# Two stacked recurrences on eight cores: a bias moved from TensorE to ScalarE, and the first nine slots arranged anew

### What does this kernel compute?

```python
def L0(h_t, z, W, b, alpha):
    Wh, Wz = W[:, :D], W[:, D:]
    def step(h, z_t):
        gate = sigmoid(h @ Wh.T + z_t @ Wz.T + b)
        h_new = tanh(h * (1.0 - alpha) + gate * z_t)
        return (h_new, h_new)
    ...
def L1(x, h0, Wx, Wh, b):
    xw = x @ Wx + b
    def step(prev_h, xw_t):
        next_h = tanh(xw_t + prev_h @ Wh)
        return (next_h, next_h)
    ...
x = x + L0(cond, x, W0, b0, alpha)
x = x + L1(x, cond, Wx, Wh, b1)
```

### What was edited?

Layer 1's bias product is left out for chunks below step 120, and the bias is given to ScalarE's tanh as a bias operand. That operand is one value for each partition, so the tanh of 128x64 becomes four of 128x16. The ring of layer 1's states grows from 4 to 16 steps, and ScalarE's waits on `x1_made` and `out_made` are dropped. ScalarE's rounding of input pieces moves from the slot's beginning: between sigmoid and tanh up to slot 7, behind the layer 0 rounding from slot 8. In slots 0 to 8 the cuts of weights, the cuts of input pieces, the steps to the second layer's scales and the filler products are dealt out differently; `CUTS_AHEAD` run behind the gates, `CUTS` behind the layer 0 cut. VectorE's wait on `leaked_made` moves up behind the first sum, and its wait on `x_paired` stays in slot 0 alone. In the scales, `find_cap` and `find_bits` are the two halves of the loop of `find_scales`.

```diff
+RING = 4, 16
...
-CUTS = ((), (), (0,), (2,), (4, 5), (6, 8), (10,), (12, 14, 15))
-POOL_CUTS = ((), (), (1,), (3,), (7,), (9,), (11,), (13,))
+CUTS_AHEAD = {7: (12,), 8: (15,)}
+CUTS = {2: (0,), 3: (2,), 4: (4,), 5: (6,), 6: (8, 10), 7: (13, 14)}
+POOL_CUTS = {2: 1, 3: 3, 4: 5, 5: 7, 6: 9, 7: 11}
+
+
+CHUNK_2_AT = {2: 0, 4: 1, 5: 2, 7: 3}
 
 RESCALE = (24, 32)
 
 SECOND_FROM = 5
 
-FILL = (0, 1, 2, 0, 1, 1, 1, 1)
+FILL = (0, 1, 2, 0, 2, 2, 2, 2)
...
+        h = [sb(f"h{layer}", [P, RING[layer], K, B]) for layer in range(2)]
...
+            if at < CHUNK[0]:
+                first = [(0, 2 * CHUNK[0] // PIECE + CHUNK_2_AT[at])] if at in CHUNK_2_AT else []
+                return first + ([(1, at - SECOND_FROM)] if at >= SECOND_FROM else [])
             if at % 2 == 0:
                 chunk = at // CHUNK[0] + 2
-                first = [(0, chunk * CHUNK[0] // PIECE + at % CHUNK[0] // PIECE)] if chunk < N0 else []
-                return first + ([(1, 1)] if at == SECOND_FROM + 1 else [])
-            if at == SECOND_FROM:
-                return [(1, 0)]
-            return [(1, (at - 3) // 2)] if SECOND_FROM < at <= T + 1 else []
+                return [(0, chunk * CHUNK[0] // PIECE + at % CHUNK[0] // PIECE)] if chunk < N0 else []
+            return [(1, (at - 3) // 2)] if at <= T + 1 else []
...
-                if ks[0] == 0:
+                bias_here = layer == 0 or c * CHUNK[1] >= ALONE
+                if ks[0] == 0 and bias_here:
                     nc.tensor.matmul(acc[:, 0], b_stat[layer][:, cols],
                                      scale_row[layer][epoch_of(c * CHUNK[layer])][:, :CHUNK[layer] * B],
                                      start=first, stop=False, skip_group_check=True)
                 for k in ks:
                     nc.tensor.matmul(acc, w_hi[layer][W_IN][:, k, cols], x_parts[:, :, :, k, :],
-                                     start=False, stop=False, skip_group_check=True)
+                                     start=first and k == 0 and not bias_here, stop=False, skip_group_check=True)
...
             load_x_scale(0, 0)
             load_unscale(0, 0)
             for at, t, u, lots in slots():
-                for piece in pieces_of(at):
-                    round_piece(*piece)
+                if t is None:
+                    for piece in pieces_of(at):
+                        round_piece(*piece)
                 if t is not None:
                     if t == 0:
                         act.wait_ge(gate_cleared, 2)
                         act.wait_ge(z_made[0], nth(0, t, n))
                         nc.scalar.activation(gate[n][:, :, :, 1], z[0][:, of(ks), :], ACT.Sigmoid,
                                              scale=unscale[0][epoch_of(t)]).then_inc(gate_made, 1)
-                    if t >= 4 and t % 2 == 0:
-                        act.wait_ge(x1_made, t // 2 - 1)
+                    for piece in pieces_of(at) if at < LAG else ():
+                        round_piece(*piece)
                     for n, ks in enumerate(HALVES):
                         act.wait_ge(arg0_made, nth(0, t, n))
                         nc.scalar.activation(h[0][:, t % 4, of(ks), :], arg0[:, of(ks), :, 1],
                             act.wait_ge(h_made[0], nth(0, t, n))
                             nc.scalar.activation(h_parts[0][:, of(ks), 0, :], h[0][:, t % 4, of(ks), :], ACT.Copy,
                                                  scale=STATE).then_inc(hi_made[0], 1)
+                    for piece in pieces_of(at) if at >= LAG else ():
+                        round_piece(*piece)
                 if at == 0:
                     for n in (2, 3):
                         round_first(n)
                 if at == EPOCH_TURN + 5:
                     load_unscale(1, 1)
                 if u is not None:
-                    if u >= 4 and u % 2 == 0:
-                        act.wait_ge(out_made, u // 2 - 1)
                     for n, ks in enumerate(pieces(1, u)):
                         act.wait_ge(z_made[1], nth(1, u, n))
-                        nc.scalar.activation(h[1][:, u % 4, of(ks)], z[1][:, of(ks), :], ACT.Tanh,
-                                             scale=unscale[1][epoch_of(u)]).then_inc(h_made[1], 1)
+                        if u >= ALONE:
+                            nc.scalar.activation(h[1][:, u % RING[1], of(ks)], z[1][:, of(ks), :], ACT.Tanh,
+                                                 scale=unscale[1][epoch_of(u)]).then_inc(h_made[1], 1)
+                        else:
+                            for k in ks:
+                                tanh = nc.scalar.activation(h[1][:, u % RING[1], k], z[1][:, k, :], ACT.Tanh,
+                                                            bias=b_in[:, K + k:K + k + 1], scale=unscale[1][epoch_of(u)])
+                            tanh.then_inc(h_made[1], 1)
                     if u < T - 1:
                         for n, ks in enumerate(pieces(1, u)):
                             act.wait_ge(h_made[1], nth(1, u, n))
-                            nc.scalar.activation(h_parts[1][:, of(ks), 0, :], h[1][:, u % 4, of(ks)], ACT.Copy,
+                            nc.scalar.activation(h_parts[1][:, of(ks), 0, :], h[1][:, u % RING[1], of(ks)], ACT.Copy,
                                                  scale=STATE).then_inc(hi_made[1], 1)
 
         @block.vector
...
                     dve.wait_ge(rec_done[layer], nth(layer, step, n))
                     if step:
                         nc.vector.tensor_reduce(z[layer][:, of(ks), :], acc(chunk), AXIS.X, ALU.add).then_inc(z_made[layer], 1)
+                        if layer == n == 0:
+                            dve.wait_ge(leaked_made, step + 1)
                     else:
                         for part in range(2):
                             nc.vector.tensor_reduce(z_first[layer][:, part, of(ks), :], acc(part), AXIS.X,
...
             for at, t, u, lots in slots():
                 if t is not None:
                     sum_parts(0, t)
+                if t == 0:
+                    dve.wait_ge(leaked_made, 1)
+                    dve.wait_ge(x_paired, 1)
                 if u is not None and u >= 1:
                     cut_h(1, u - 1)
                 if t is not None:
-                    dve.wait_ge(leaked_made, t + 1)
-                    dve.wait_ge(x_paired, t // 2 + 1)
                     for n in range(2):
                         gate_input(t, n)
                 if at == 0:
                     take_trace(IN1)
                 if at == 1:
-                    cut_first(2)
+                    cut_first(1)
                 if at == 2:
                     take_trace(REC1)
                     dve.wait_ge(w_in_scale_made[1], 1)
                 if at == 3:
                     take_root(REC1)
-                if at == TAKE1:
+                if at == 4:
+                    find_bits(0, 1)
+                if at == 5:
                     dve.wait_ge(scales_made[1], 1)
                     fill_scale_row(1, 0)
+                cut_second(at, CUTS_AHEAD)
                 for n in peaks_of(at):
                     find_x_peak_part(n)
                 if at == EPOCH_TURN:
                 if t is not None and t < T - 1:
                     cut_h(0, t)
                 if at == 0:
-                    cut_first(1)
                     take_root(IN1)
                 if at == 1:
-                    cut_first(3)
+                    for n in (2, 3):
+                        cut_first(n)
                 if at == 3:
-                    find_scales(0, (1,))
-                cut_second(at)
+                    find_cap(0, 1)
+                cut_second(at, CUTS)
                 if at == EPOCH_TURN + 2:
                     find_ratios()
                 if at == EPOCH_TURN + 3:
...
             pool.wait_ge(x_loaded[0], DMA_INC)
             pair_x(0)
             for at, t, u, lots in slots():
-                for n in POOL_CUTS[at] if at < len(POOL_CUTS) else ():
-                    if n == POOL_CUTS[2][0]:
-                        pool.wait_ge(w_in_scale_made[1], 1)
-                    if n == POOL_CUTS[5][0]:
-                        pool.wait_ge(scales_made[1], 1)
+                if at in POOL_CUTS:
+                    pool.wait_ge(scales_made[1] if POOL_CUTS[at] // CUT_PIECES == W_REC else w_in_scale_made[1], 1)
                     pool.wait_ge(rec_done[0], nth(0, t, 0))
-                    cut_second(n)
+                    cut_second(POOL_CUTS[at])
                 if t is not None:
                     if t < T - 1:
                         pool.wait_ge(lo_made[0], nth_state(0, t))
```

More of the change, by code:

```diff
@@ L172, in cond_recurrences @@
         h_parts = per_layer(sb, "h_parts", [P, K, 2, B], F16)
-        h = per_layer(sb, "h", [P, 4, K, B])
+        h = [sb(f"h{layer}", [P, RING[layer], K, B]) for layer in range(2)]
         z = per_layer(sb, "z", [P, K, B])
@@ L283, in second_pieces, with cuts_by_dve, cuts_by_pool @@
```

(50 more changed lines are left out.)

### What does the profiler show before the change?

The page is one execution under the profiler, slowest core; times in us unless marked ns, Lnnn a source line. Parts: engine busy times, 40 slices in busy tenths (PEclk is TensorE's granted clock), DMA queues, the critical chain, the costliest instruction groups (busy, mean ns, idle before and its releaser), DMA issues.

```text
span 350.7 us, 23596 instructions; the slowest of 8 cores (346.6 to 350.7 us)
## 1 busy us (share of the span) xinstructions
PE 337.5 (96%) x10136; PEld 314.5 (90%) x10136; DVE 261.5 (75%) x1280; ACT 240.1 (68%) x1179; POOL 127.6 (36%) x342
## 2 busy tenths in 40 slices
PE   8898879999999999999999999999999999999996
PEld 4457669999999999999999999999999999998874
DVE  3578889997988877777777777777777777667743
ACT  3236657776777777777777777777777777777742
POOL 2003873343333443343334433333343333333311
PEclk9989899999999999999999999999999999999999
DMA  7995000010000000000000000100010010001000
GB/s 147 344 279 195 3 4 6 4 35 5 34 7 35 4 34 7 4 34 7 35 4 35 7 34 4 37 4 34 5 36 6 4 36 6 34 5 35 6 32 33
DMA packets 5432, 14.12 MB, mean 40 GB/s; under 512 B 720, under 2 KB 976, under 8 KB 5328
## 3 DMA queue, kind: packets, MB, share of 16 engines
q1 hardware_dynamic: 5328, 12.62, 11.2%
HBM read 8.43 MB, written 4.19 MB: 36 GB/s over the span
## 4 chain that ended last, share of the span: by engine, by line
PE 86%; DVE 7%; ACT 3%; issue 2%; DMA 1%; POOLq 0%; POOL 0%; DVEq 0%; ACTq 0%
PE acc L431 30%; PE acc L421 26%; PE acc L401 15%; PE acc L403 8%; PE acc L397 2%; DVE w_lo_in L812 1%; PE gate L336 1%; PE acc L579 1%; DVE h_parts L877 1%; ACT h L653 1%; DVE z L856 1%; DVE arg L869 1%; PE acc L336 1%; ACT gate L647 1%; DMA small_in<-small 1%
## 5 line engine op out<-in xcount | busy, mean ns | idle before, releaser
L856 DVE TENSOR_REDUCE z<-acc 128x32 f32<-128x64 f32 (+1 forms) x389 | 94.5, 244 | 67.0 <-PE acc L431 45.9
L401 PE MATMUL acc<-x_parts,w_hi_in 128*128 128x128 f16 (+1 forms) x752 | 112.6, 236 | 0.0
L421 PE MATMUL acc<-h_parts,w_in 128*128 128x16 f16 x2816 | 110.4, 169 | 0.9 <-ACT h_parts L691 0.6
L431 PE MATMUL acc<-h_parts,w_in 128*128 128x32 f16 x2816 | 107.7, 176 | 0.4
L983 POOL TENSOR_TENSOR x_leaked<-h,leak 128x64 f32<-128x64 f32 x127 | 43.0, 338 | 173.3 <-DVE h_parts L877 173.3
L403 PE MATMUL acc<-x_parts,w_lo_in 128*128 128x64 f16 (+1 forms) x752 | 103.2, 201 | 0.0
L421 PEld LDWEIGHTS acc<-h_parts,w_in 128*128 128x128 f16 x2816 | 92.8, 96 | 5.6 <-ACT h_parts L691 3.3
L431 PEld LDWEIGHTS acc<-h_parts,w_in 128*128 128x128 f16 x2816 | 89.7, 96 | 1.0 <-issue 0.3
L401 PEld LDWEIGHTS acc<-x_parts,w_hi_in 128*128 128x128 f16 x752 | 68.0, 97 | 1.8
L877 DVE SCALAR_TENSOR_TENSOR h_parts<-h,h_parts 128x32 f16<-128x32 f32 (+1 forms) x388 | 65.8, 197 | 5.1 <-ACT h_parts L691 3.0
L653 ACT ACTIVATE h<-arg 128x32 f32<-128x32 f32 x256 | 51.7, 231 | 25.4 <-DVE arg L869 25.0
(11 more groups left out here) (106 smaller groups left out, 316.8 us busy)
## 6 DMA issues: line engine op xcount, KB each, us to landing
out<-outs SPq DMA_DIRECT2D x15, 256.0 KB, 2.2
x_in<-x SPq DMA_DIRECT2D x5, 512.0 KB, 17.5
w_rec<-wh SPq DMA_DIRECT2D x4, 512.0 KB, 12.2
x_in<-x SPq DMA_DIRECT2D x6, 256.0 KB, 10.1
w_in<-wz SPq DMA_DIRECT2D x2, 512.0 KB, 6.5
w_in<-wx SPq DMA_DIRECT2D x2, 512.0 KB, 10.7
out<-outs SPq DMA_DIRECT2D x1, 192.0 KB, 1.9
out<-outs SPq DMA_DIRECT2D x1, 64.0 KB, 1.6
```

The source lines that it names most:

```text
L401: nc.tensor.matmul(acc, w_hi[layer][W_IN][:, k, cols], x_parts[:, :, :, k, :], start=False, stop=False, skip_group_check=True)
L421: mm = nc.tensor.matmul(acc[:, 0, at, :], w_rec(layer, step, 1)[:, k, g * P:(g + 1) * P], h_parts[layer][:, k, 0, :], start=first and step ...
L431: mm = nc.tensor.matmul(acc[:, :, at, :], w_rec(layer, step, 0)[:, k, g * P:(g + 1) * P], h_parts[layer][:, k, :, :], start=False, stop=k ...
L856: nc.vector.tensor_reduce(z[layer][:, of(ks), :], acc(chunk), AXIS.X, ALU.add).then_inc(z_made[layer], 1)
```

### How fast was the old version?

| | |
|---|---|
| time, median of 3 | 352.67 us (352.62 to 353.25) |
| profiled execution | 352.54 us, span 350.7 us on core 3 |
| busy: TensorE, VectorE, ScalarE, GpSimd | 337.5, 261.5, 240.1, 127.6 us |
| chain that ended last | PE 86%, DVE 7%, ACT 3%, issue 2% |
| 110 to 200 us: TensorE, VectorE, ScalarE, GpSimd | 89.99, 69.40, 67.92, 34.39 us of 90, granted clock 1.00 |
| 40 to 50 us: TensorE, VectorE, ScalarE, GpSimd | 7.89, 7.93, 6.83, 8.19 us of 10, granted clock 0.83 |

### Did it help?

Slower: a run takes 8.4% more time than it did.

The changed kernel took 381.62 us (median of 4, 380.64 to 383.12) against 352.75 us (352.62 to 353.25): a ratio of 1.0844, 95% interval 1.0818 to 1.0869. The forecast was 348.8 us.

A forecast was written before the change was run, and what follows sets the result against it. From slot 8 on TensorE was taken to bind, in slots 0 to 7 a chain through VectorE. The sum was 352.7 - 3.6 (bias products) + 0.2 (stalls) - 0.5 (first slots) = 348.8 us, range 347.2 to 351.2.

The forecast's parts named there:

- What bound the kernel before: From slot 8 on, TensorE's gapless product stream binds, busy 89.99 of 90 us between 110 and 200 us.
- The worth of the removed products: Layer 1 up to step 119: 120 bias products of 0.03 us, hidden by nothing, gain 3.6 us.
- The price of the four tanh parts: Layer 1's tanh on ScalarE: four parts following at perhaps 0.12 us make it about 0.3 us longer.
- The slack: Layer 1's rounded state is ready 0.4 us before its product starts; about 0.1 us remains after the change.
- The strongest way to the other side: Four-part tanh exceeds the slack by 0.06 us in 120 slots, +7.2 us, ending about 356 us; slower given 0.07.
- ScalarE gets room by the new place of the input rounding: Input rounding moves into ScalarE's idle time ahead of layer 1's tanh; no stall in most slots, 0.2 us given back.
- Slots 0 to 8: Start of the kernel, on VectorE's chain: 1.6 us gained in slots 0 to 7, about 1.1 lost in slot 8, net 0.5.
- the last cut of the weights behind slot 8's gates: Slot 8: first layer 1 product waits for cut 15, its sum precedes layer 0's state on VectorE; about 1.1 us lost.
- the scales' bits: Slots 0 to 7: bits leave VectorE's place between one state and the next sum, gain 0.4 us.
- The two weight cuts: Slots 0 to 7: two of ten cuts leave VectorE's place between state and next sum, gain about 0.9 us.
- the cut of first inputs: Slots 0 to 7: one cut leaves VectorE's place between state and next sum, gain 0.3 us.
- The filler products that I called free: Early slots: extra filler products on TensorE cost nothing in a stage where TensorE waits.

### Why was the prediction wrong?

**What bound the kernel before: right.** TensorE's stream of products set the slot, 2.34 us of it, and the sum, tanh and rounding of layer 1 lay inside. With the bias product and the single tanh put back, and everything else of the change kept, the slot was 2.336 us again and the kernel took 354.47 us.

**The worth of the removed products: right in kind, too high.** I counted 120 products of 0.03 us, 3.6 us. With the products gone and one tanh that has a bias operand, the kernel took 352.00 us, 2.5 us less than with them (354.47); with the products gone and four parts without the operand it took 353.29 us, 1.2 us less. The slot got 0.023 us shorter in both (2.313 against 2.336 us), so a product is worth nearer 0.02 than 0.03 us.

**The price of the four tanh parts: this step failed, and it decided the result.** I estimated that parts of 16 columns follow each other after 0.12 us, from a pair of rounding instructions of 0.35 us, and so made the tanh 0.3 us longer, 0.1 us inside the slack. But those instructions had no bias operand. The four parts took 0.91 us in place of 0.26, 0.65 us more. Without the operand the same four took 0.53 us and the kernel 353.29 us. So of the 0.65 us, 0.27 are the split, which my estimate had about right, and 0.38 are the operand, four times 0.1 us, which the estimate left out. The Trainium skill, "ScalarE: Activation LUTs", section "What ACT_TABLE_LOAD costs", says that each operand that is a pointer to one value per partition adds about 93 ns to an activation. The traces agree within 10 ns: 298 against 202 ns for 16 columns, and 342 against 257 ns for 64.

**The slack: right, and it was the threshold.** The rounded state was there 0.4 us ahead of its product. A lengthening of 0.27 us (four parts without the operand) or 0.09 us (one tanh with the operand) fits, and both kernels stay on TensorE's stream with slots of 2.313 us. With 0.65 us, layer 1's own loop from product through sum, tanh and rounding to the next product is 2.58 us long and becomes what the slot waits for. The main cause of the 29 us is this: about 0.25 us a slot, 25.3 us between slots 12 and 120 alone. The move of the bias alone, in the kernel before, took 389.23 us; with it undone 27 of the 29 us were gone. A second loop, from layer 1's rounding through its cut, the scan, tanh and rounding of layer 0 and an input rounding back to layer 1's tanh, came out as long, 2.59 us. With the input rounding taken out of it the slot stayed at 2.583 us, so layer 1's own loop is enough to set it.

**The strongest way to the other side: the right mechanism, too small.** I named it, a tanh that exceeds the slack, but let it exceed by 0.06 us and came to 356 us. It exceeded by 0.25 us in some 120 slots.

**ScalarE gets room by the new place of the input rounding: the room was there, but it gave back little.** Moved once more, into the gap before the layer 0 tanh, it left ScalarE idle for 0.21 us ahead of layer 1's tanh, and the kernel took 382.17 us. A loop that is bound by latency isn't helped by free time on its engine. In the old order, where the rounding stood before the sigmoid, the loss was greater still (389.23 us), on a loop through both layers that held this rounding; that kernel lacked the rest of the change too, so how much of the difference is the order's isn't shown.

**Slots 0 to 8: a gain of 0.5 us forecast, a loss of about 1 us found.** I summed 1.6 us of gain up to slot 7 and 1.1 us of loss in slot 8. The traces have 0.8 us of gain to slot 8's sigmoid, and with the single tanh slot 8 took 3.82 us against 2.33, a loss of 1.5. The cause named in the prediction, the last cut of the weights behind slot 8's gates, is shown for most of it. In the changed kernel TensorE waited 0.88 us for that cut, and the sum of layer 1 then 1.06 us for TensorE:

```profile
48.33 0.56 PE L427 MATMUL acc<-h_parts,w_lo_rec 128*128 128x16 f16 x16 [0.88 <-DVE w_lo_rec L831]
...
49.33 0.49 DVE L880 TENSOR_REDUCE z_first<-acc 128x64 f32<-128x128 f32 x2 [1.06 <-PE acc L437]
```

Moved back to slot 7 (with the single tanh) the cut made slot 8 1.0 us shorter. Slot 7 grew by 0.4 us on the four cores whose granted clock stayed at 1.00 and by 0.8 to 0.9 us on the four where it fell to 0.50, and the whole took 352.99 us against 354.47. Of the gain, the scales' bits are borne out: I gave them 0.4 us, and slot 3 fell from 3.18 to 2.61. The two weight cuts, to which I gave 0.9 us, brought about a quarter of that: slots 4 to 7 together went from 12.49 to 12.24 us, and slot 7, which kept two cuts behind its layer 0 cut and had one more input piece, took 3.49 us as before. And the cut of first inputs, to which I gave 0.3 us, was miscounted. It left slot 0 (2.97 to 2.68 us), but slot 1 now runs two there in place of one (2.20 to 2.64 us). The filler products that I called free did hold a sum up in one run, the one with the cut back in slot 7, where they fell into a stretch at half clock.

Behind slot 120 the changed kernel lost another 4.2 us (378.6 - 341.91 against 350.7 - 318.20). Seven more slots with the four parts explain some 1.8 us of it. Some 1.5 us go with TensorE's granted clock, by comparison of cores of the same execution. On the slowest core it was 0.50 from 343 to 345 us, and slot 121 took 3.15 us; on core 0, at 1.00 there, it took 2.57. On the slowest core it was again 0.62 and 0.53 from 363 to 367 us, and core 6, at 1.00 there, needed 0.9 us less from slot 126 to its end. The kernel before stayed at 1.00 from 317 us to its last product. The remaining microsecond stays open.

### What carries over to other kernels?

An instruction that is moved off a full engine is paid for on another, and it isn't the other engine's busy share that counts but the loop that runs through it: write that loop down with its slack (here 0.4 us) before choosing what to add. Price a short instruction with exactly the operands that it will have: at 16 columns the bias operand cost half as much again as the rest, and splitting one instruction into four pays for the operand four times. Where a value per partition must differ by block, a form that keeps one instruction, or one that keeps the product on TensorE (0.02 to 0.03 us each here), is to be weighed against that.

### What did the runs show of the hardware?

A bias operand of one value per partition made a tanh 85 ns (64 columns) to 96 ns (16 columns) longer, and set back the next one as much: parts followed each other after 0.20 us with it and 0.11 us without.

TensorE's granted clock fell to 0.50, which is 1.2 GHz, once between 40 and 57 us on the slowest core of all four kernels whose stretches of 2 us were read, for some 3 us before and for some 7 us changed. Before, it was at 0.50 between 42 and 44 us, behind a stretch (38 to 40 us) with TensorE busy for 1.21 of 2 us, where VectorE's cuts set the end anyway. In the changed kernel the stretches are these:

```profile
46.00:48.00 2.00, 0.96 (x22) 0.65 (x18) 1.86 (x8) 0.59 (x4) 0.61 (x2) 1.00 0.00 0
48.00:50.00 2.00, 1.66 (x48) 1.54 (x48) 0.91 (x4) 0.62 (x4) 0.00 (x0) 0.86 0.04 8
50.00:52.00 2.00, 1.70 (x40) 1.58 (x41) 1.65 (x10) 1.51 (x8) 0.58 (x2) 0.50 0.00 0
52.00:54.00 2.00, 2.00 (x60) 1.88 (x58) 1.52 (x7) 1.73 (x10) 0.75 (x2) 0.50 0.02 4
54.00:56.00 2.00, 2.00 (x53) 2.00 (x50) 1.77 (x9) 1.45 (x9) 0.46 (x1) 0.50 0.05 12
```

TensorE had waited 0.88 us for the last cut of slot 8, and then ran at half clock through most of slots 9 and 10, where its stream is full. Slots 9 to 11 took 2.81, 2.98 and 2.78 us (before 2.42, 2.42 and 2.70), so beside the 0.25 us that every slot lost the half clock cost some tenths of a microsecond. The cores of one execution agree: slots 8 to 11 of the changed kernel took 12.03 us on core 3, whose clock stayed at 1.00 between 40 and 58 us, and 12.70 on core 7. In the kernel before three of the eight cores had no fall there. The changed kernel has more filler products in slots 4 to 7 and its fall came later on the slowest core, but it wasn't gone; no run tried the filler products alone.
